# Grouping of the work between two layers: the second token group combined and split whole, one convolution bank ahead of the prefix counts

## The diff under test

VectorE combines, normalises and splits all 16 tiles of group 1 at once, and outputs the banks 1, 2 and 3 of group 0's convolution after the split. SyncE issues the loads of all 16 tiles before it reloads the Toeplitz part of the last channels. TensorE convolves one bank of group 1, not two, before the prefix counts, and two after them.

```diff
             expert_io(0, 1, toeplitz=True)
-            load_outputs(0, range(TG // 2))
+            load_outputs(0, range(TG))
             sp.wait_ge(s_cv, 1)
             load_toeplitz(D - TC, TC, 0, s_tlast)
-            load_outputs(0, range(TG // 2, TG))
             sp.wait_ge(s_cv, D // CB + 1)
...
             old_parts_scattered(G)
-            combine(0, 1, LOWER)
-            statistics(1, LOWER)
-            deviations(1, LOWER)
+            combine(0, 1, ALL)
+            statistics(1, ALL)
+            deviations(1, ALL)
             conv_output(0, [0])
             split_tiles("conv_a", 1, 1)
-            combine(0, 1, UPPER)
-            statistics(1, UPPER)
-            deviations(1, UPPER)
-            conv_output(0, [1, 2])
             split_tiles("conv_b", 1, 1)
-            conv_output(0, [3])
+            conv_output(0, [1, 2, 3])
             statistics(0, ALL)
...
             logits(1, 0)
-            conv(1, [1, 2])
+            conv(1, [1])
             prefix_counts(1, 0)
-            conv(1, [3])
+            conv(1, [2, 3])
             logits(1, 1)
```

## The computation

```python
def ffn(x):                                   # 8 experts, the 2 best per token
    gate = softmax(einsum('btc,ce->bte', x, Wg) + bg)
    h = relu(einsum('btc,ech->bteh', x, W1) + b1)
    y = einsum('bteh,ehc->btec', h, W2) + b2
    top, idx = top_k(gate, 2)
    return sum(take_along_axis(y, idx[..., None], 2) * softmax(top)[..., None], 2)

def conv(x):                                  # per channel d: y = irfft(rfft(x) * rfft(kernel_d)) + D_d x
    ...

x = x + 0.5 * ffn(layernorm(x))
x = x + conv(layernorm(x))
x = x + 0.5 * ffn(layernorm(x))
```

## The kernel as it stood

| what | before |
|---|---|
| device time, median of 3 (lowest to highest) | 560.99 us (559.78 to 561.11) |
| the profiled execution: its time, its span | 560.77 us, 559.0 us |
| busy share of the span: TensorE (PE), VectorE (DVE), ScalarE (ACT), GpSimd (POOL) | 64%, 64%, 47%, 55% |

### One profiled run, no edit

One profiled execution on the slowest core, in us unless ns is written; L12 is line 12 of the kernel. 1 busy time (PEld: TensorE's weight loads), 2 busy tenths in 40 slices (PEclk: granted clock), 3 DMA queues, 4 the chain that ended last, 5 costly groups with the idle time before them and its releaser, 6 DMA issues.

```text
span 559.0 us, 17151 instructions
## 1 busy us (share of the span) xinstructions
PE 358.5 (64%) x5970; PEld 339.0 (61%) x5970; DVE 356.6 (64%) x1113; ACT 264.7 (47%) x711; POOL 308.8 (55%) x346
## 2 busy tenths in 40 slices
PE   1410330996677698468887699460399999999400
PEld 0410330985576697468867589460399998999400
DVE  8899787676667547998339876867044443444706
ACT  2411470797676455334542461060177776777300
POOL 3003787677777658624420000577777777777860
PEclk9999999999988988987875555555599999999955
DMA  8997111332322599877337030011333333335517
GB/s 250 400 421 295 53 41 54 93 87 73 82 77 79 143 321 363 247 216 203 109 101 229 2 126 30 31 50 52 95 94 96 98 96 96 98 98 160 166 63 226
DMA packets 77443, 78.47 MB, mean 140 GB/s; under 512 B 9689, under 2 KB 68721, under 8 KB 76849
## 3 DMA queue, kind: packets, MB, share of 16 engines
q1 hardware_dynamic: 66882, 56.50, 33.4%
q0 software_dynamic: 9856, 20.79, 11.0%
q10 hardware_dynamic: 624, 0.08, 0.1%
HBM read 46.06 MB, written 31.28 MB: 138 GB/s over the span
## 4 chain that ended last, share of the span: by engine, by line
issue 27%; PE 26%; POOL 18%; DVE 13%; DMA 10%; ACT 3%; POOLq 1%; SPq 1%; DVEq 0%; ACTq 0%
PE bank L1054 23%; POOL slot_x L474 12%; POOL pair_y L488 5%; DMA xs<-slot_x 3%; DMA slot_x<-xrow,slots 3%; DMA pair_y<-ysb,rowid 3%; PE bank L1105 2%; DVE xa L916 2%; POOLq L79 1%; DMA yg<-pair_y 1%; DVE xm L698 1%; ACT hsplit L590 1%; DVE xm L958 1%; DVE toep L989 1%; DVE hsplit L884 1%
## 5 line engine op out<-in xcount | busy, mean ns | idle before, releaser
L884 DVE SCALAR_TENSOR_TENSOR hsplit<-bank,hsplit 128x512 f16<-128x512 f32 x156 | 107.6, 690 | 112.0 <-ACT hsplit L590 110.8
L1054 PE MATMUL bank<-w2p,hsplit 128*128 x1872 | 135.9, 225 | 31.4 <-DVE hsplit L884 31.2
L474 POOL DMA_INDIRECT slot_x<-xrow,slots x128 | 129.3, 1011 | 39.1 <-issue 32.3
L1054 PE MATMUL bank<-xt,w1p 128*128 128x128 f16 x1872 | 138.6, 227 | 2.3 <-ACT xt L584 0.9
L1054 PEld LDWEIGHTS bank<-w2p,hsplit 128*128 128x128 f16 x1872 | 115.1, 101 | 37.5 <-DVE hsplit L884 36.7
L1054 PEld LDWEIGHTS bank<-xt,w1p 128*128 x1872 | 118.1, 102 | 4.3 <-ACT xt L584 2.6
L590 ACT ACTIVATE hsplit<-bank 128x512 f16<-128x512 f32 x156 | 95.1, 610 | 40.1 <-PE bank L1054 39.1
L488 POOL DMA_INDIRECT pair_y<-ysb,rowid x78 | 76.8, 985 | 58.8 <-ACT ysb L596 32.0
L488 POOL DMA_INDIRECT pair_y<-toep x78 | 81.6, 1046 | 23.8 <-issue 19.8
L584 ACT ACTIVATE xt<-bank 127x256 f16<-127x256 f16 x156 | 60.8, 391 | 39.7 <-PE bank L1105 39.6
L540 ACT ACTIVATE hsplit<-xa,nmr,rstd 128x128 f32<-128x128 f32 x80 | 37.6, 496 | 71.5 <-DVE nmr L687 58.7
(11 more groups left out here) (154 smaller groups left out, 435.8 us busy)
## 6 DMA issues: line engine op xcount, KB each, us to landing
toep<-kern_d SPq DMA_DIRECT2D x16, 896.0 KB
slot_x<-toep SPq DMA_DIRECT2D x4, 2515.5 KB, 17.2
xs<-slot_x SPq DMA_DIRECT2D x78, 64.5 KB
toep<-slot_x SPq DMA_DIRECT2D x78, 64.5 KB
toep<-in_L_ffn_W_dram SPq DMA_DIRECT2D x2, 2048.0 KB, 13.1
toep<-kern_d SPq DMA_DIRECT2D x2, 2048.0 KB, 8.4
toep<-pair_y SPq DMA_DIRECT2D x32, 128.0 KB, 2.7
xa<-in_L_attn_x_dram SPq DMA_DIRECT2D x4, 512.0 KB, 5.8
```

What stands on the lines that cost most here:

```text
L474: pool.indirect_dma_start(out=slot_x[layer][g], out_offset=bass.IndirectOffsetOnAxis(ap=slots[:, q, k, t:t + 1].bitcast(U32), axis=0), in_ ...
L884: V.scalar_tensor_tensor(hl[:, n % HRING, :], HB[n % HRING][:, :], 0.0, hh[:, n % HRING, :], ALU.max, ALU.subtract).then_inc(s_hl, 1)
L1054: return nc.tensor.matmul(o, lhsT=a, rhs=b, start=start, stop=stop)
```

## Forecast, written ahead of the run

The end was taken to move with VectorE's finishing of group 0's slots, for which GpSimd waits. Gains of 3.6 + 3.4 = 7.0 us from 561.0 gave 554.0 us, 552.2 to 556.8 in 8 of 10 cases.

## Measured

Change in run time: -0.89%.

| | before | after |
|---|---|---|
| device time, median of 20 runs each (lowest to highest), us | 559.87 (555.18 to 564.87) | 554.74 (550.23 to 558.48) |
| ratio to before, 95% interval | | 0.9911 (0.9885 to 0.9936) |
| the profiled execution: time, span, us | 560.77, 559.0 | 556.03, 554.3 |

The kernel is 5.1 us (0.9%) faster. The single runs of either kernel lie 8 to 10 us apart, so the traces are compared by stretches between marks that both have, and not by the time from the start. The first mark is TensorE's second pair of reversals of group 0, the last is GpSimd's first copy for the scatter.

A forecast was written before the change was run, and what follows sets the result against it.

The forecast's parts named there:

- GpSimd's scatter sets the end: Between the layers: GpSimd waits for group 0's slots until 353.86 us, then runs without slack, so the end moves with that.
- The prefix counts, 3.4 us: Before the scan: with one bank ahead of the counts, not two, VectorE's idle 3.42 us goes, the end 3.4 us earlier.
- The banks behind the counts delay nothing: Group 1's two later banks cost nothing, since GpSimd takes group 1's slots only some 42 us after group 0's.
- The router products 3.6 us earlier: TensorE's 3.72 us idle in group 1's reversal goes; bank 0 of group 1 and router products begin some 3.6 us earlier.
- VectorE should end combining at about 297.5 us: Group 1's combining ends then, as upper loads no longer wait behind the Toeplitz reload; the split is done at 312.5 us.
- keep ahead: VectorE outputs banks 1 to 3 by about 316.9 us, so group 0's deviations end 3.4 us earlier, still ahead.
- The Toeplitz reload comes in time: The Toeplitz part, issued about 1 us later and needed only near 311 us, should be there.
- The lower clock as the way to a slower end: Last expert stage: six blocks at half the clock give back 9 us, kernel 563 us; chance of slower 0.02.

## Review

### Why the prediction was right, and where its sum was not

**The outcome.** The kernel became 5.1 us faster (559.87 to 554.74 us). The main cause is the order of TensorE's banks (a bank is a quarter of the convolution of one group). With one bank instead of two ahead of the prefix counts, and nothing else changed, the time from TensorE's first router transpose to VectorE's finished slots fell from 24.61 to 21.20 us, and the kernel took 556.08 us against 560.01 (ratio 0.9952, 0.9915 to 0.9989). Combining and splitting the group whole, by itself, gave 558.75 us (0.9986, 0.9955 to 1.0018). Direction and range (552.2 to 556.8 us) held. The predicted gain, 3.6 us from earlier router products and 3.4 us from earlier prefix counts, 7.0 us together, was too large, because the first term was mis-sized. That 554.0 us lies so near the measured 554.74 us is partly luck: the sum started from 561.0 us, the median of three runs, and the median of 20 runs of the same kernel is 1.1 us lower.

**GpSimd's scatter sets the end: right.** It was said that the end moves with the start of GpSimd's scatter of group 0. From its first copy to the end of the span, seven traces (the kernel before, the changed kernel twice, and four variants of it) show 204.3 to 205.3 us, whatever was changed ahead of it. What is gained before the scatter arrives at the end.

**The prefix counts, 3.4 us: right.** It was said that VectorE stands idle for 3.42 us until TensorE has made the counts, and that with one bank less ahead of them this idle time goes. In all five traces with the new order the stretch from router transpose to slots is 21.18 to 21.21 us, in both with the old order 24.61: 3.4 us, with or without the group combined whole. TensorE now waits 1.35 us there for VectorE's one-hot rows, so VectorE's chain has no more to win from TensorE at this place.

**The banks behind the counts delay nothing: right as far as seen.** The time from the scatter's start to the end, which has group 1's router work and scatter in it, is no longer with two banks behind the counts (204.3 us with the bank order alone) than with one (205.1).

**The router products 3.6 us earlier: wrong in size.** The step that failed is "VectorE should end combining at about 297.5 us", 9 us from the first addition at 288.44. That is the time of the additions alone, and puts the waiting for loads at nothing. Of that waiting, 0.79 us could be read in the profile before: the lower tiles' additions waited that long already. The rest came with the merging. Before, the upper tiles' loads had the lower half's normalising and splitting to hide behind, and merging the halves took that cover away. In the profile after, the additions waited 2.76 us for loads, 1.96 of it ahead of upper tiles, and took 11.8 us. In a second profile of the same kernel they waited 1.78 us, 1.03 of it ahead of upper tiles, and took 10.7 us. So VectorE's stretch from the first addition to group 0's normalising factors, which was to shrink from 38.8 us to some 35.4, took 38.5 and 37.4 us. Counted from TensorE's second pair of reversals of group 0, a mark ahead of all that the change touches, the router products came 1.2 and 2.4 us earlier, not 3.6.

With the upper tiles' loads left out (all additions were still made, on what the places held, so the output is another), the additions took 9.4 us and ended 0.2 us behind the predicted place, counted from the same mark. The stretch to the factors shrank to 36.1 us, the router products came 3.7 us earlier, and the scatter 7.1 us, the size that was predicted. That is shown in one trace and not at the end: this kernel took 554.41 us, the whole change run beside it 553.33 us, with intervals of some 3 us to either side.

It was also said that group 0's factors would "keep ahead" of TensorE. They did not: before, TensorE started the router products without a wait for them; in every kernel that combines the group whole it waited, 1.93 to 2.02 us with all loads and 1.42 us without the upper ones. VectorE's chain, and not TensorE's, sets the router products after the change.

What makes the upper loads late is shown only in part. The ring that they land in has 8 places, so such a load may start only when the tile 8 places earlier has been added, and it is then 3.0 to 5.1 us under way, while VectorE is through the 8 tiles between in about 4.5 us. The longest wait, 1.75 us, was for a load that had waited at most 0.3 us for its place and took 5.1 us to land. But halving the bytes of every load did not help: these loads took 1.9 to 3.8 us, and the additions still waited 1.92 us for upper tiles.

The Trainium skill, in "DMA: Bandwidth & Descriptors", section "Rules for kernel authors", advises to issue a load early, compute, and wait on its semaphore late, so that its fixed cost overlaps. The traces agree: the upper loads before took 4.5 to 9.0 us to land, beside the Toeplitz reload, and nobody waited for them; after, they took 3.0 to 5.1 us, and VectorE waited.

**The Toeplitz reload comes in time: right, but later than said.** The reload of the last channels' part of the Toeplitz matrices was issued at 296.62 us, not 293.66, some 2.3 us later counted from the reversals and not about 1 us. It landed 9.1 us later, at 305.7 us, and by the pace of its matmuls TensorE needs it only near 311 us (an estimate). TensorE shows no wait for a transfer in group 0's convolution.

**The lower clock as the way to a slower end: did not happen.** The rival was that the shifted work meets a lower granted clock in the last expert stage. Between 410 and 500 us the granted clock is 1.00 of full speed before and after (the 2.4 GHz level), and the time from scatter to end did not grow.

**What stays open.** Combining the group whole is worth 2.0 us by the traces with the old bank order (70.19 to 68.21 us from the reversals to the scatter), and 0.7 to 1.9 us with the new (66.25 to 65.56 and 64.36), where traces differ by about 0.5 us for no cause in the kernel. Its worth at the end is within what the runs can tell from nothing. How the load waits divide between the 8 places, the pace of the issues and the time under way wasn't settled; a kernel with a longer ring was not run.

### What to carry to other kernels

Merging two half-size passes saves their fixed chain once (2.7 us here, with the upper loads left out), but it also removes the work behind which the second half's loads were hidden. Count the loads' round trip through the ring of buffers as well, not the arithmetic alone. In a list that an engine goes through in order, put the short product that another engine is waiting for (here the prefix counts) ahead of every long piece of work that nobody needs yet; how much may stand before it is read off the time at which its input is ready. When single runs spread by more than the effect, measure stretches between two marks in the trace: the 3.4 us here came out within 0.03 us in seven traces, while at the end 12 runs could place it only between 0.6 and 4.8 us.

### What the runs showed of the hardware that was not expected

A single load of 128 KB (a tile's expert outputs, in rows of 512 bytes) took 2.2 to 5.1 us from issue to landing with others like it in flight, at 233 GB/s and a DMA busy share of 0.84 (288 to 294 us of the profile after). With 64 KB a load the median was 1.9 us and not 3.0. The waits between VectorE's additions then shrank to 1.92 us, against 2.76 and 1.78 us in the two traces with 128 KB, and what was left of them was all ahead of upper tiles. The work between the layers starts up to 5.7 us apart from one execution to another (279.94 to 285.68 us at the same reversal, in seven traces), ahead of anything that differs between the kernels.
